# Masked products of three sequence pairs on GpSimd, more row buffers for the expert tiles, and new instruction orders

**Trace summary.** How to read it: one execution, slowest core, us unless ns; L and a number is a source line. 1 busy time by engine, 2 the same in 40 slices (tenths; PEclk the granted TensorE clock), 3 DMA queues, 4 the chain that set the end, 5 groups by cost and what they waited for, 6 DMA issues and landing times. The chain is left out here.

```text
span 805.4 us, 13738 instructions
## 1 busy us (share of the span) xinstructions
PE 672.0 (83%) x3713; PEld 513.4 (64%) x3713; DVE 559.1 (69%) x1642; ACT 515.6 (64%) x1223; POOL 465.1 (58%) x366
## 2 busy tenths in 40 slices
PE   3778798699879999999999999999986946577773
PEld 2447466467657776877787778778875735456552
DVE  3848949887997998799789968987873363142331
ACT  3896886986787898689969986797623211222220
POOL 2012032327164377766875876688787677476765
PEclk9889999888979999999999999999998688799997
DMA  4020001112023464465446543755565677778863
GB/s 146 16 60 1 1 27 33 53 40 81 7 73 110 108 194 97 114 161 149 105 106 179 112 100 81 193 136 129 129 160 129 147 183 160 188 164 193 176 144 27
DMA packets 81275, 88.86 MB, mean 110 GB/s; under 512 B 7360, under 2 KB 67696, under 8 KB 81200
## 3 DMA queue, kind: packets, MB, share of 16 engines
q1 hardware_dynamic: 54528, 61.37, 26.4%
q0 software_dynamic: 26672, 26.62, 18.6%
HBM read 54.50 MB, written 33.46 MB: 109 GB/s over the span
## 5 line engine op out<-in xcount | busy, mean ns | idle before, releaser
L544 POOL DMA_INDIRECT out<-xs x142 | 227.3, 1600 | 102.9 <-issue 52.0
L514 POOL DMA_INDIRECT rows<-payload,pos x128 | 132.7, 1036 | 77.9 <-DVE pos L1662 38.9
L1470 DVE SCALAR_TENSOR_TENSOR xbc<-T,table,xbc 128x511 f32<-128x511 f32 (+2 forms) x192 | 142.4, 746 | 10.9 <-ACT xbc L833 6.4
L1721 DVE SCALAR_TENSOR_TENSOR hid<-FV,wt,sg 128x256 f32<-128x256 f32 x142 | 61.9, 478 | 62.4 <-ACT sg L882 38.2
L889 ACT ACTIVATE xt<-FX 128x256 f32<-128x256 f32 x71 | 27.1, 381 | 100.9 <-PE FX L2298 88.1
L882 ACT ACTIVATE sg<-FG,wt 128x256 f32<-128x256 f32 x142 | 59.4, 472 | 48.6 <-PE FG L2308 44.6
L2151 PE MATMUL T<-h,win 128*128 128x512 f32 x128 | 73.9, 670 | 17.1 <-DVE xbc L1470 11.9
L2321 PE MATMUL FX<-wt,hid 128*128 128x128 f32 x568 | 85.0, 294 | 1.5 <-DVE hid L1721 1.1
L2308 PE MATMUL FG<-xt,wt 128*128 128x256 f32 x284 | 78.4, 401 | 8.6 <-DMA wt<-in_wt 4.4
L1729 DVE SCALAR_TENSOR_TENSOR xs<-FX,xs 128x128 f32<-128x128 f32 x142 | 43.0, 345 | 58.9 <-PE FX L2321 50.9
L472 POOL TENSOR_TENSOR rstd<-var,table 128x8 f32<-128x8 f32 x16 | 28.7, 1793 | 93.1 <-DVE var L1416 86.0
(11 more groups left out here) (210 smaller groups left out, 1341.3 us busy)
## 6 DMA issues: line engine op xcount, KB each, us to landing
wt<-in_wt SPq DMA_DIRECT2D x71, 386.0 KB
xs<-rows SPq DMA_DIRECT2D x71, 258.0 KB
x<-in_x SPq DMA_DIRECT2D x8, 512.0 KB
out<-x SPq DMA_DIRECT2D x8, 512.0 KB
out<-xs POOLq DMA_INDIRECT x142
rows<-pad SPq DMA_DIRECT2D x8, 258.0 KB
rows<-payload,pos POOLq DMA_INDIRECT x128
gate_a<-gates SPq DMA_DIRECT2D x8, 128.0 KB, 3.7
```

Of the source, the lines that this page charges most:

```text
L514: pool.indirect_dma_start(d["rows"], bass.IndirectOffsetOnAxis(ap=pos[:, k, n:n + 1], axis=0), payload[:, n, :], None).then_inc(scattered, 16)
L544: pool.indirect_dma_start(d["out"], bass.IndirectOffsetOnAxis(ap=xs[:, t % XSR, c, PAY - 1:PAY].bitcast(U32), axis=0), xs[:, t % XSR, c, 0 ...
L1470: last = nc.vector.scalar_tensor_tensor(out=xbc[:, t, k, tap:L], in0=T[:, k, 0:L - tap], scalar=w, in1=xbc[:, t, k, tap:L], op0=ALU.mult, ...
L1721: last = nc.vector.scalar_tensor_tensor(out=hid[:, t % 2, f, :], in0=FV[:, f * TR:(f + 1) * TR], scalar=wt[:, t % WR, B12 + FT + f:B12 + F ...
```

**Old kernel.**

| | before |
|---|---|
| time, median of 3 | 803.6 us |
| span of the profiled execution | 805.4 us |
| TensorE busy | 672.0 us (83%) |
| VectorE busy | 559.1 us (69%) |
| ScalarE busy | 515.6 us (64%) |
| GpSimd busy | 465.1 us (58%) |

**Computes.**

```python
h = layernorm(x) * (1 + ca) + sa
x = x + ga * mamba2(h)          # in-projection, causal conv of 4 taps, silu, scan, gate, RMS norm, out-projection
h = layernorm(x) * (1 + cb) + sb
x = x + gb * moe(h)             # top 2 of 8 experts, silu(g) * v, 256 hidden features

def step(h, inp):               # the scan, 4 heads of 64, state 128
    dA_t, dtx_t, B_t, C_t = inp
    h = h * dA_t[:, :, None, None] + dtx_t[..., None] * B_t[:, None, None, :]
    y = jnp.einsum('bhpn,bn->bhp', h, C_t)
```

**Patch.** For pairs 0 to 2 GpSimd makes the masked products, one wide instruction (128x1024) for each chunk, and ScalarE's `masked_da` calls of these pairs are gone; ScalarE keeps them for pairs 3 to 7. The rows of expert tiles 43 to 63 get 21 buffers of their own, in the arrays `mda`, `decay` and `xbc` once the last pair has read them, and the ring of 7 serves the other tiles. The 0/1 operands of the rank matmuls are BF16 in place of F32R. The lists of calls of all five engines and of the DMA queue are written anew; the functions `root_*` and `pool_weight_by_d` are defined but not called. The work of a call is otherwise the same.

```diff
+OWN = 43
+EXTRA = 21
+POOL_MASKS = (0, 1, 2)
...
-        before_r = sb("before_r", [P, P], F32R)
-        ones_r = sb("ones_r", [P, P], F32R)
+        before_b = sb("before_b", [P, P], BF16)
+        ones_b = sb("ones_b", [P, P], BF16)
+        ones = sb("ones", [P, P])
...
+        spent = [buf[:, 0:XSR * 2 * PAY].rearrange("p (n c m) -> p n c m", n=XSR, c=2) for buf in (
+            mda[:, :, :, :].rearrange("p c n t -> p (c n t)"), decay[:, :, :, :, :].rearrange("p c k h t -> p (c k h t)"),
+            xbc[:, :, :, :].rearrange("p t k l -> p (t k l)"))]
...
+        def rows_of(t):
+            n = slot(t)
+            return xs[:, n, :, :] if n < XSR else spent[(n - XSR) // XSR][:, (n - XSR) % XSR, :, :]
...
+        def masks_made(eng, p, c):
+            eng.wait_ge(*((pool_mda, C * sum(q < p for q in POOL_MASKS) + c + 1) if p in POOL_MASKS
+                          else (mda_ready, C * (p - sum(q < p for q in POOL_MASKS)) + c + 1)))
...
-                landed(sp_, t - XSR)
+                if not is_own(t):
+                    landed(sp_, t - XSR - (EXTRA if OWN + EXTRA <= t < OWN + EXTRA + XSR else 0))
+                elif t < OWN + XSR:
+                    sp_.wait_ge(seg_psum, J * NP)
+                elif t < OWN + 2 * XSR:
+                    sp_.wait_ge(ya_psum, C * NP)
+                else:
+                    sp_.wait_ge(yb_psum, (C - 1) * NP)
...
+            def pool_mask(f, c):
+                pool.wait_ge(da_ready, f + 1)
+                wait(pool, seg_psum, J * (f - 1) + 2 * c + 2)
+                nc.gpsimd.tensor_tensor(out=mda[:, c, :, :], in0=upto[:, :].unsqueeze(1).to_broadcast([P, J, P]),
+                                        in1=wide(da[:, c * J:(c + 1) * J], P), op=ALU.mult).then_inc(pool_mda, 1)
...
             weight_by_dt(0, 3)
+            pool_mask(1, 0)
+            pool_mask(1, 1)
+            pool_mask(1, 2)
             power_y(0)
+            pool_mask(1, 3)
+            weight_by_dt(1, 0)
             power_norm2(0)
-            weight_by_dt(1, 0)
```

More of the change, by code:

```diff
@@ L238, in program @@
         b3_in, sel_ready = sem("b3_in"), sem("sel_ready")
-        xs_in = [sem(f"xs_in{k}") for k in range(XSR)]
+        xs_in = [sem(f"xs_in{k}") for k in range(XSR + EXTRA)]
         xt_psum, xt_ready = sem("xt_psum"), sem("xt_ready")
@@ L337, in _ @@
[L337 to L372, removed]
@@ new lines, in _ @@
+            load_gates(1)
+            store_x1(0)
+            reload_x(3)
+            store_dump()
+            load_gates(2)
+            store_x1(1)
+            reload_x(4)
+            load_gates(3)
+            load_weights(0)
+            load_rows(0)
+            store_x1(2)
+            load_weights(1)
+            reload_x(5)
+            load_rows(1)
+            load_rows(2)
+            load_rows(3)
+            load_weights(2)
+            load_rows(4)
+            load_rows(5)
@@ new lines, in _ @@
+            load_rows(6)
+            load_weights(3)
+            load_rows(7)
+            load_weights(4)
+            load_weights(5)
+            load_gates(4)
+            load_rows(8)
+            load_weights(6)
+            load_weights(7)
+            store_x1(3)
+            reload_x(6)
+            load_weights(8)
+            load_weights(9)
+            load_rows(9)
+            load_weights(10)
+            load_rows(10)
+            load_rows(11)
+            load_rows(12)
+            load_weights(11)
@@ new lines, in _ @@
+            load_weights(12)
+            load_weights(13)
+            load_rows(13)
+            load_rows(14)
+            load_weights(14)
+            load_weights(15)
+            load_weights(16)
+            load_rows(15)
+            load_rows(16)
+            load_gates(5)
+            store_x1(4)
+            reload_x(7)
+            load_weights(17)
+            load_weights(18)
+            load_rows(17)
+            load_rows(18)
+            load_rows(19)
+            load_weights(19)
@@ new lines, in _ @@
+            load_rows(20)
+            load_weights(20)
+            load_rows(21)
+            load_rows(22)
+            load_gates(6)
+            load_weights(21)
+            load_rows(23)
+            load_weights(22)
+            load_weights(23)
+            load_weights(24)
+            load_rows(24)
+            load_rows(25)
+            load_weights(25)
+            load_weights(26)
+            load_rows(26)
+            load_rows(27)
+            load_weights(27)
+            load_rows(28)
@@ new lines, in _ @@
+            weight_by_dt(3, 2)
+            weight_by_decay(3, 2)
+            power_norm1(5)
+            add_out(0)
+            weight_by_dt(3, 3)
+            scatter(2, 0)
+            scatter(2, 1)
+            scatter(2, 2)
+            scatter(2, 3)
+            add_out(1)
+            second_weight(2)
+            add_out(2)
+            scatter(2, 4)
+            add_out(3)
+            power_y(3)
+            scatter(2, 5)
+            scatter(2, 6)
+            add_out(4)
+            power_norm2(3)
@@ new lines, in _ @@
+            scatter(2, 7)
+            weight_by_dt(4, 0)
+            weight_by_decay(4, 0)
+            add_out(5)
+            weight_by_dt(4, 1)
+            weight_by_decay(4, 1)
+            weight_by_dt(4, 2)
+            add_out(6)
+            power_norm1(6)
+            weight_by_decay(4, 2)
+            add_out(7)
+            add_out(8)
+            scatter(3, 0)
+            scatter(3, 1)
+            scatter(3, 2)
+            scatter(3, 3)
+            weight_by_dt(4, 3)
+            add_out(9)
@@ new lines, in _ @@
+            second_weight(3)
+            scatter(3, 4)
+            add_out(10)
+            scatter(3, 5)
+            add_out(11)
+            power_y(4)
+            scatter(3, 6)
+            scatter(3, 7)
+            add_out(12)
+            power_norm2(4)
+            weight_by_dt(5, 0)
+            add_out(13)
+            weight_by_decay(5, 0)
+            weight_by_dt(5, 1)
+            weight_by_dt(5, 2)
+            weight_by_decay(5, 1)
+            add_out(14)
+            power_norm1(7)
@@ new lines, in _ @@
+            weight_by_decay(5, 2)
+            add_out(15)
+            add_out(16)
+            scatter(4, 0)
+            weight_by_dt(5, 3)
+            scatter(4, 1)
+            scatter(4, 2)
+            scatter(4, 3)
+            add_out(17)
+            second_weight(4)
+            add_out(18)
+            scatter(4, 4)
+            scatter(4, 5)
+            add_out(19)
+            power_y(5)
+            add_out(20)
+            power_norm2(5)
+            scatter(4, 6)
+            add_out(21)
@@ new lines, in _ @@
+            conv_first(4, 7)
+            z_silu(4, 1)
+            take_yt(3, 3)
+            masked_da(4, 2)
+            squares(3, 3)
+            z_silu(4, 2)
+            z_silu(4, 3)
+            modulate1(5)
+            expert_silu(5)
+            expert_input(6)
+            conv_silu(4, 3)
+            decay_exp(4, 0)
+            decay_exp(4, 1)
+            masked_da(4, 3)
+            decay_exp(4, 2)
+            decay_exp(4, 3)
+            decay_exp(4, 4)
+            decay_exp(4, 5)
@@ new lines, in _ @@
+            expert_input(20)
+            z_silu(6, 0)
+            squares(5, 2)
+            masked_da(6, 0)
+            masked_da(6, 1)
+            expert_input(21)
+            expert_silu(20)
+            conv_first(6, 6)
+            conv_silu(6, 1)
+            conv_silu(6, 2)
+            z_silu(6, 1)
+            z_silu(6, 2)
+            take_yt(5, 2)
+            squares(5, 3)
+            conv_first(6, 7)
+            z_silu(6, 3)
+            masked_da(6, 2)
+            take_yt(5, 3)
@@ new lines, in _ @@
+            conv_taps(4, 0)
+            conv_taps(4, 1)
+            take_logits(2)
+            expert_hidden(0)
+            top_two(2)
+            which_two(2)
+            next_state(3, 2)
+            shift_norm1(5)
+            expert_out(0)
+            y_chunk(3, 1)
+            rows(2)
+            expert_hidden(1)
+            conv_taps(4, 2)
+            conv_taps(4, 3)
+            expert_out(1)
+            y_chunk(3, 2)
+            expert_hidden(2)
+            softplus_rest(4)
@@ new lines, in _ @@
+            expert_out(2)
+            conv_taps(4, 4)
+            expert_hidden(3)
+            conv_taps(4, 5)
+            y_chunk(3, 3)
+            expert_out(3)
+            expert_hidden(4)
+            conv_taps(4, 6)
+            conv_taps(4, 7)
+            expert_out(4)
+            mean_square(3)
+            residual(3)
+            moments2(3)
+            expert_hidden(5)
+            new_tiles(2)
+            softplus_exponent(5)
+            shift_norm2(3)
+            keep_fade(4)
@@ new lines, in _ @@
+            expert_out(5)
+            masked_g(4)
+            gated_wo(4)
+            mix_chunk(4, 0)
+            expert_hidden(6)
+            mix_chunk(4, 1)
+            mix_chunk(4, 2)
+            next_state(4, 0)
```

(247 more changed lines are left out.)

1575 lines of the change are left out of this document (749 added, 826 removed).

**After the run.** The kernel now needs 2.6% more time.

The changed kernel takes 824.7 us, the median of 4 runs (820.8 to 828.9), against 803.0 us for the kernel before; the ratio is 1.026, with a 95% interval of 1.021 to 1.031. The forecast was 789 us, in a range of 774 to 806. The profiled execution of after took 820.8 us; its span is 818.9 us, 13.5 us over the span of before.

The account below looks back on a forecast made before the run. The prediction held the front bound by chains with ScalarE tightest, the middle by full TensorE, the tail by the last pair's routing and scatter; 803.6 - 12 (front) - 3 (tail) = 788.6, forecast 789 us, range 774 to 806.

Parts of the forecast that it names:

- the middle: Stretch where TensorE is full, 48.8 of 50 us; claimed no order or engine swap helps; front's gain passes through; no own term.
- the sum: Whole kernel: 803.6 us less 12 us for the front and 3 us for the tail, giving 788.6 us.
- lists that fit the waits worse than the old ones: Rival: GpSimd's in-order list and slowed VectorE delay the front 2 to 3 us a pair; 812 us, chance of slower 0.17.
- the 12 us saved in the front: Front, up to about 250 us: masks moved off ScalarE save 4 us a pair, 12 us for three pairs.
- the tightest link: Front: no engine full, chains set the pace, ScalarE tightest, busy 33.9 of 40 us from 80 to 120 us.
- an estimate of 2.3: Front: a 128x1024 masked product on GpSimd estimated at 2.3 us, 9.2 us a pair.
- not 6 to 7: Front: TensorE claimed idle 6 to 7 us in 40, so ScalarE's relief does not come back whole.
- 3 us for the own buffers: Tail: tiles 43 to 48 and the refill behind tile 49 gain 3 us; most row waits are the last pair's scatter.

**Why the forecast was wrong.**

**The main cause.** The kernel is slower because the new lists, from pair 3's to pair 7's attention, make TensorE wait more and run part of the time at half clock (a granted clock of 0.50). Some 1,740 matmuls took 317 us there in place of 297: 8.8 us more idle, 11.2 us more busy at a mean granted clock of 0.96 in place of 1.00. The count matches to within 5 matmuls. With only this middle put back to the old order, on all engines and the DMA queue, the stretch took 294 us and the kernel 810.0 us in place of 824.7.

**The step that failed** was the middle, for which the sum had no term at all. The forecast said of it that "no order and no engine swap helps there, because its work stays the same", as if order could not hurt either; it cost 20 us there, 297 to 317. TensorE was busy 48.8 of 50 us at full clock, which left little to gain and much to lose. The forecast allowed for lists that fit the waits worse than the old ones only as a rival, at 812 us and with 0.17 for slower, and it priced that rival by 2 to 3 us for each of the three pairs of the front. The second term that failed was the 12 us saved in the front, of which nothing came (below). The work of the middle did not stay quite the same either: with BF16 in place of F32R operands in the rank matmuls and the old lists, the stretch took 292.6 us in three kernels where before took 297.0. A full engine in a hand-fitted schedule is a risk to be priced when every list is rewritten.

**How the waits came.** A mixing product is VectorE's product of decay and attention matrices, 128x1024. In the new VectorE list three or four of a pair stand ahead of the first `next_state` (the copy that TensorE's next state matmuls wait for), in place of two, and they fall beside GpSimd's `xdt` and `xdecay` products. A mixing product takes 1.21 to 1.23 us in the kernel before and up to 6.34 us after; their sum rose from 38.2 to 51.1 us (32 of them), and GpSimd's `xdt` products rose from 36.9 to 46.2 us. `next_state` stood behind the longest one, and TensorE waited 3.6 us. The Trainium skill, page SBUF — State Buffer, section "Who interferes with whom", says that a VectorE instruction with two SBUF inputs contends with a GpSimd instruction that reads SBUF, and that issue order decides who blocks. The trace agrees that products of both kinds are longer where they overlap: 6.34 us in place of 1.22 on VectorE, and 1.61 to 1.64 us on GpSimd, where the shortest take 1.03. It shows the VectorE product as started first and ended last, so it doesn't bear out who blocks whom. With the mixing products moved apart the kernel took 819.6 us: of the 21 us 5 came back by the medians, 8 by the ratios to the kernel before. That run is no full test: its mixing products still took 47.2 us in all, and the half clock grew. So the stretched products are a part of the cause, and how large a part is not shown.

**How the clock fell.** A granted clock of 0.50, the level of 1.2 GHz, followed the 3.6 us wait at once. It also came, with the mixing products moved apart, after a stretch in which TensorE was busy 16.0 of 16 us, the last of it transposes, 16 matmuls of 4 columns and 16 of 64. The half clock from 250 to 600 us was 0 us before, 23.9 after, 34.1 with the products moved apart, 3.4 with the old middle. The Trainium skill, page TensorE: Matmul & The Clock Gate, section "Terms", counts the penalty as the throttled time times what the clock lacks, half here; 23.9 us would be 12 us by it, as an estimate, and the trace agrees with 11.2 us of longer busy time. That the narrow matmuls next to each other bring the clock down is not shown: with three calls moved so that wide ones stand between the narrow ones, and the mixing products apart, one execution took 811.1 us and four took 819.4 to 821.4. With the three calls moved alone the half clock was 14.6 us and the time that of after, 825.1 us.

**The front.** Forecast: ScalarE the tightest link, 12 us saved by taking 29 us of masks off it. With the masks alone on GpSimd the kernel took 807.3 us against 804.2, a ratio of 1.003 (1.000 to 1.006), and pair 3 began at the same 251 us. The size of the work was right (2.04 us for a wide mask against an estimate of 2.3), its worth was not. That ScalarE is the tightest link was read from the stretch of 80 to 120 us alone. From 120 to 160 us VectorE is busy 38.3 of 40 us and ScalarE 30.9; from 160 to 200 us TensorE has 36.5, VectorE 30.2 and ScalarE 29.3, and TensorE is idle 3.5 us, not 6 to 7. With the masks alone moved, TensorE waited no less from 60 to 250 us: 13.7 us for ScalarE (12.6 before) and 18.5 us for VectorE (15.8 before). The new lists of the front, with these masks and the old lists behind them, cost 3.7 us (809.0 us against 804.2; ratio 1.005).

**The tail.** Forecast: 3 us for the own buffers. With them and the BF16 operands alone the kernel took 801.1 us against 804.2, a ratio of 0.994 (0.991 to 0.997), or 4.8 us. That the number is near is luck as far as the trace tells: the kernel was 7.4 us ahead at pair 7's attention, at 540.5 us, before the first load into an own buffer at 622 us, and the part behind pair 7's attention was 3.6 us longer than in before. So in this trace the gain doesn't come from the own buffers. Some 4 us of it fit the BF16 operands, which were in no term, though no run has them alone; 3.0 us stood already at pair 3's attention. The waits for the last pair's rows stayed in after: 10.0 and 8.8 us, where they were 11.9 and 8.6. After made the part behind pair 7's attention 10.5 us shorter than before. With the old middle, and the same buffers and lists behind it, that part took 258.2 us, against 257.4 in before and 246.9 in after. So neither the buffers nor the new lists of the tail shortened it by themselves: a part of the time lost in the middle doesn't reach the end. What holds the end back there stays open.

**What stays open.** Which calls of the middle, besides the mixing products, carry the rest of its 20 us, how much of it is waits and how much half clock, and why four of five executions with narrow and wide matmuls alternating and the mixing products apart took 819 us and more. Even in the fifth, with 10.2 us of half clock, the stretch took 308.8 us and TensorE was idle 16.0 us of it, against 294 and 7.4 with the old middle; so the waits count for much of the loss. Putting back TensorE's list and part of VectorE's without the others gave 861.2 us, so single lists can't be judged apart.

**What to carry to other kernels.**

An engine that is full at full clock gives little to gain by order and much to lose: price a rewrite of the lists in that stretch by what a few waits of some us would cost, with the half clock behind them. Take lists back by stretch on all engines together, not engine by engine: the old middle on all gave 810.0 us, the old middle on TensorE with a part of VectorE 861.2. The busiest engine of one stretch with idle time everywhere need not be the bottleneck, and another stretch can have another: look at all of them and at who waits for it, since taking 29 us off ScalarE here brought nothing. Test the small parts of a change by themselves too: the BF16 operands looked like a detail here and go with some 4 us.

**What the runs showed of the hardware.**

- One VectorE product of two SBUF operands (128x1024, f32) lasted 6.34 us instead of 1.22 while four GpSimd products of 128x512 ran; these took 1.61 to 1.64 us each, where the shortest of the kernel take 1.03.
- GpSimd's wide product with two broadcast inputs (128x1024) took 1.90 us each, within 5 ns, in the kernel with the masks alone, and 2.04 us on the mean with the new lists.
- TensorE's granted clock fell to 0.50 at 416 us with TensorE busy 16.0 of the 16 us before, in the kernel with the mixing products moved apart. It fell there without an idle gap ahead of it.
- The same program varies along with the granted clock: with three calls of TensorE's list moved and the mixing products apart, one execution took 811.1 us at a mean of 0.929, and four took 819.4 to 821.4 at 0.917 to 0.924.
- The 32 rank matmuls with `ones` of the middle kept TensorE busy 4.22 us with F32R operands and 1.44 us with BF16; a weight load of theirs took 192 ns and 96 ns on the median.
